# A fused attention and ternary-FFN layer on eight cores: three moves in the order of emission

## The diff under test

Three moves. In phase A the transposes of the normalised tile are emitted at the head of the tile that uses them, that is behind the K transposes of the tile before, and no longer ahead of them. In phase B the row maximum, the exponential and the V matmuls of chunk 0 are emitted before the next tile's Q projection, the other seven chunks behind it as before. In phase C the eight maxima over the GELU's output are emitted at the head of the tail, and no longer each behind its GELU.

```diff
@@ phase A
-                def a_xnT(kt):
-                    emit_tr(xnA[kt % 2], f"xnA{kt % 2}", 8, xnfmA, "xnfmA",
-                            lambda j: j * 128, f"A{kt}.xn", per_chunk=True,
-                            ev_alt=True)
-
                 def a_pe(kt):
                     xn, xntok = xnA[kt % 2], f"xnA{kt % 2}"
...
+                    emit_tr(xn, xntok, 8, xnfmA, "xnfmA", lambda j: j * 128,
+                            f"A{kt}.xn", per_chunk=True, ev_alt=True)
                     for wi, (bks, wsb, wtok, btok, brows) in enumerate((
...
-                    if kt + 1 < NT_K:
-                        a_xnT(kt + 1)
                     emit_tr(kro, "kro", 8, big0, "big0",
                             lambda j, kt=kt: j * S + kt * 128, f"A{kt}.k",
                             ev_alt=True)
@@ phase B
-                def stage2(qt):
+                def stage2(qt, kcs=range(8)):
...
+                    if 0 in kcs:
+                        v_op(... reduce_max(stc(10), st2[:, 8:16]) ...)
+                        s_op(... stc(11) = -INV_SCALE * stc(10) ...)
-                    for kc in range(8):
+                    for kc in kcs:
...
                         drip_weight_work(0, 1)
+                    if 7 not in kcs:
+                        return
...
+                    stage2(qt, kcs=range(1))
                     if qt + 1 < NT_Q:
                         stage1_pe(qt + 1)
-                    stage2(qt)
+                    stage2(qt, kcs=range(1, 8))
@@ phase C
-                    v_op(lambda e, hc=hc: e.reduce_max(      # in c_mid, behind gelu hc
...
             def c_tail(tt):
+                for hc in range(8):
+                    v_op(lambda e, hc=hc: e.reduce_max(
+                            st2[:, 8 + hc:9 + hc], hbuf[:, hc * 512:(hc + 1) * 512],
                             axis=AX.X, apply_absolute_value=True),
                          [f"hbuf#{hc}"], [f"hm{hc}"], f"C{tt}.hm{hc}")
```

More of the change, by code:

```diff
@@ L510, in build_nc @@
                 a_lnops(0)
-                a_xnT(0)
                 for kt in range(NT_K):
@@ L695, in emit_scores @@
                         drip_weight_work(1, 0)
-                def stage2(qt):
+                def stage2(qt, kcs=range(8)):
                     xin, xtok = xinB[qt % 2], f"xinB{qt % 2}"
[L699 to L706, removed]
-                    for kc in range(8):
+                    if 0 in kcs:
+                        v_op(lambda e: e.reduce_max(stc(10), st2[:, 8:16],
+                                                    axis=AX.X),
+                             [f"smx{kc}" for kc in range(8)], ["qM"],
+                             f"B{qt}.rmax")
+                        s_op(lambda e: e.activation(out=stc(11), in_=stc(10),
+                                                    func=AF.Identity,
+                                                    scale=-INV_SCALE),
+                             ["qM"], ["ebias"], f"B{qt}.eb")
+                    for kc in kcs:
                         bk_i = kc % 4
@@ L984, in c_mid, with c_tail @@
                          f"C{tt}.g{hc}")
+            def c_tail(tt):
+                for hc in range(8):
                     v_op(lambda e, hc=hc: e.reduce_max(
-                            st2[:, 8 + hc:9 + hc],
-                            hbuf[:, hc * 512:(hc + 1) * 512],
+                            st2[:, 8 + hc:9 + hc], hbuf[:, hc * 512:(hc + 1) * 512],
                             axis=AX.X, apply_absolute_value=True),
                          [f"hbuf#{hc}"], [f"hm{hc}"], f"C{tt}.hm{hc}")
-            def c_tail(tt):
                 v_op(lambda e: e.reduce_max(stc(CQ + 15), st2[:, 8:16], axis=AX.X),
```

## What the kernel has to compute

```python
xn = _layernorm(x, axis=-1)                       # x: (4, 4096, 1024) f32
# attention, one head of width 1024
q = xn @ Wq.T + bq;  k = xn @ Wk.T + bk;  v = xn @ Wv.T + bv
q = q * t + rotate_every_two(q) * t               # t: sin/cos table
k = k * t + rotate_every_two(k) * t
probs = softmax(einsum('bsh,bth->bst', q, k) / sqrt(512))
attn = einsum('bst,bth->bsh', probs, v)
# FFN, hidden width 4096, activations to 8 bits per row, weights to -1, 0, 1
h = layernorm(xn, gamma, beta)
h = gelu(qlinear(h, w1, b1))                      # act_quant(h) x weight_quant(w1)
ffn = qlinear(h, w2, b2)
x = x + attn + ffn
```

## The kernel as it stood

| what | value |
|---|---|
| time, median of 2 runs | 2860.32 us (2860.17 to 2860.47) |
| the profiled execution, its own time | 2851.93 us |
| its span on the slowest core | 2850.4 us |
| cores' spans | 2830.3 to 2850.4 us |
| PE busy | 1808.5 us (63%) |
| DVE busy | 1382.8 us (49%) |
| ACT busy | 1056.4 us (37%) |
| phase A tiles, 60 to 540 us | PE 349.18, DVE 198.05, ACT 134.19 us busy, clock 0.88 |
| phase B, 540 to 1620 us | PE 739.37, DVE 417.58, ACT 473.64 us busy, clock 0.86 |
| phase C, 1640 to 2850 us | PE 706.55, DVE 752.44, ACT 436.87 us busy, clock 0.78 |

### Its profile

The page is one execution under the profiler, slowest core; times in us unless marked ns, Lnnn a source line. Parts: engine busy times, 40 slices in busy tenths (PEclk is TensorE's granted clock), DMA queues, the critical chain, the costliest instruction groups (busy, mean ns, idle before and its releaser), DMA issues. The chain is left out here.

```text
span 2850.4 us, 32264 instructions; the slowest of 8 cores (2830.3 to 2850.4 us)
## 1 busy us (share of the span) xinstructions
PE 1808.5 (63%) x7652; PEld 702.1 (25%) x7652; DVE 1382.8 (49%) x2220; ACT 1056.4 (37%) x2813; POOL 142.8 (5%) x265
## 2 busy tenths in 40 slices
PE   0088888867665665777776703666666666666666
PEld 0033333322222222222232201222222222222222
DVE  2344444423332333444444305666666666666664
ACT  0033333324443443444545403333343334334332
POOL 0000000000000000111111102000000000000000
PEclk9988888878888887889999956777777778878788
DMA  3211111112222322343443271000000000000000
GB/s 105 92 53 56 56 56 56 56 45 87 84 85 70 93 90 88 114 128 124 137 145 110 82 258 38 23 23 23 23 23 23 23 23 23 23 23 23 23 16 16
DMA packets 53102, 187.88 MB, mean 66 GB/s; under 512 B 7467, under 2 KB 7599, under 8 KB 51894
## 3 DMA queue, kind: packets, MB, share of 16 engines
q0 software_dynamic: 29280, 100.73, 10.8%
q1 hardware_dynamic: 23638, 85.08, 9.6%
HBM read 152.17 MB, written 33.55 MB: 65 GB/s over the span
## 5 line engine op out<-in xcount | busy, mean ns | idle before, releaser
L969 PE MATMUL ps<-big,xqfm 128*128 128x512 bf16 x1024 | 271.9, 413 | 92.8 <-ACTq L180 92.8
L680 PE MATMUL ps<-big,qfm 128*128 128x512 bf16 x1024 | 253.8, 407 | 111.8 <-ACTq L180 91.5
L732 PE MATMUL ps<-big,pT 128*128 128x512 bf16 x1024 | 266.2, 406 | 44.3 <-ACTq L180 44.2
L1031 PE MATMUL ps<-big,hqfm 128*128 128x512 bf16 x1024 | 281.0, 437 | 0.0
L349 ACT COPY hqfm<-psT 128x128 bf16<-128x128 bf16 x512 | 136.3, 266 | 340.5 <-PE psT L339 295.3
L339 PE MATMUL psT<-identb,nhq 128*128 128x128 bf16 x512 | 87.7, 230 | 237.0 <-DVEq L180 180.5
L723 ACT COPY pT<-psT 128x128 bf16<-128x128 bf16 x512 | 136.3, 266 | 136.8 <-PE psT L717 79.2
L468 PE MATMUL ps<-wk_mix,xnfmA 128*128 128x512 bf16 x512 | 175.1, 503 | 0.0
L680 PEld LDWEIGHTS ps<-big,qfm 128*128 128x128 bf16 x1024 | 101.7, 102 | 251.9 <-issue 157.2
L969 PEld LDWEIGHTS ps<-big,xqfm 128*128 128x128 bf16 x1024 | 95.7, 103 | 229.8 <-issue 151.5
L339 PE MATMUL psT<-identb,xnA 128*128 128x128 bf16 x256 | 37.7, 221 | 177.4 <-ACTq L180 159.3
(11 more groups left out here) (151 smaller groups left out, 2430.8 us busy)
## 6 DMA issues: line engine op xcount, KB each, us to landing
wch<-w1T POOLq DMA_DIRECT2D x64, 512.0 KB, 4.9
wch<-w2T POOLq DMA_DIRECT2D x64, 512.0 KB, 4.3
xinA<-x_full SPq DMA_DIRECT2D x32, 512.0 KB, 3.5
schi<-sck_hi SPq DMA_DIRECT2D x32, 256.0 KB, 2.7
xinB<-x_own SPq DMA_DIRECT2D x16, 512.0 KB, 5.1
partial<-outB POOLq DMA_DIRECT2D x16, 512.0 KB, 6.6
w1q_sp<-wst POOLq DMA_DIRECT2D x32, 256.0 KB, 2.5
w2q_sp<-wst POOLq DMA_DIRECT2D x32, 256.0 KB, 2.4
```

The lines of the kernel that those rows point to most:

```text
L680: t_op(lambda e, ej=ej, kc=kc, bk_i=bk_i, qf=qf: e.matmul(ps_[bk_i][:], qf[:, ej * 128:(ej + 1) * 128], big0[:, ej * S + kc * 512:ej * S + ...
L732: e.matmul(ps_[bk2][:], pT[sub][:], big1[:, kt64 * H + half * 512: kt64 * H + half * 512 + 512], start=first, stop=(kt64 == 31)),
L969: t_op(lambda e, dj=dj, hc=hc, bk_i=bk_i: e.matmul(ps_[bk_i][:], xqfm[:, dj * 128:(dj + 1) * 128], big0[:, dj * FF + hc * 512:dj * FF + hc ...
L1031: e.matmul(ps_[bk2][:], hqfm[:, hj16 * 128:(hj16 + 1) * 128], big1[:, hj * H + half * 512: hj * H + half * 512 + 512], start=(hj == 0), st ...
```

## On the chip

Change in run time: +2.3%.

The changed kernel takes 2922.66 us (median of 9 runs, 2919.02 to 2929.84) against 2858.04 us for the kernel before (median of 8 runs beside it): plus 64.6 us, ratio 1.0229 with a 95% interval of 1.0210 to 1.0248. It is slower, by a little over 2%. The forecast was 2909 us, within 2872 to 2935. Executions in which one die was over 1% longer than the other at a lower granted clock are left out of every median here: two of six of the kernel with the move of phase A alone, and one of the kernel before in each of the two sets of rounds of the experiments.

What follows compares the result with a forecast made beforehand. PE was taken to set the pace in phase A, VectorE to run from job to job in phase C, and phase B to wait on VectorE and DMA-paced quantisation. 2860 + 25 + 6 + 18 = 2909 us, 2872 to 2935 in 8 of 10 cases.

Steps and rivals of the forecast that it cites:

- Phase A, forecast 25 us: Phase A: all eight slow K copies now stand before the next matmuls, exposing about 0.8 us a tile, 25 us in 31 tiles.
- Phase B, uncovered exponential: Phase B, first transposes of the probabilities: PE idles some 4.6 us instead of 3.76; net plus 0.4 us, 6 in 15 tiles.
- Phase B, later quantisations: Phase B, eight tiles: second quantisation behind the Q projection's VectorE work, later ones some 2.2 us late; plus 18 us.
- Phase C, forecast 0: Phase C: VectorE runs from job to job; the move swaps maxima and quantisation and leaves their sum, 0 us.
- The other side: Phase B: earlier first quantisation empties VectorE's queue, eight waits of 5.29 us go, minus 42 us; with phase A's 25, 2843 us.

## Review

### Why the prediction was right in direction and short in size

The main cause of the measured loss of 64.6 us is that two moves left slow work of ScalarE and VectorE in front of what PE waits for. In phase A the copies of the K transposes, which alternate between ScalarE and VectorE, now stand in full ahead of the next tile's matmuls: phase A grew from 447.1 to 475.2 us, by 28 us. In phase B the exponential of the first chunk was put where its input isn't ready: in the tiles in which VectorE sums the FFN's weights, the row maximum stands behind those sums and the waits for their loads, and with the Q projection no longer there to fill the time PE idles 13.44 us where it idled 8.09 (one tile's row), for some 26 us in all. Another 16 us come from the tiles in which VectorE quantises those weights.

- **Phase A, forecast 25 us: right.** The argument was that the K copies take 0.41 us each since they share a dependency name, that only half of them used to stand ahead of the matmuls, and that all eight would now. The stretch from the first transpose to the first K matmul grew from 4.08 to 4.91 us, by the forecast 0.8 us. Phase A grew by 28.1 us, and with this move alone the kernel took 23.7 us more (2881.52 us). With a name per column block, phase A took 423.4 us in the old order and 422.5 us in the new one: the shared name is the cause, and the order matters only through it. Of the 28.1 us the 31 steps of 0.8 us make 25; where the other 3 lie was not traced.
- **Phase B, uncovered exponential, forecast 0.4 us a tile and 6 us in all: the step that failed.** The sum held that the last chunk's maximum ends 1.7 us behind the scores and that PE would idle 4.6 us where it had idled 3.76. (The difference of these two is 0.8 us a tile; how it became 0.4 was not said.) They were read in a tile with quantisations and taken for all. In such tiles the idle time came out as said, 4.5 to 5.2 us. In the tiles with weight sums the row maximum starts 10 to 12 us behind the scores, and PE idled 13.44 us. The time from the scores' end to the second chunk's transposes grew from 19.3 to 23.6 us in that tile, and the stretches of phase B up to its seventh output by 4.3 + 21.4 us, where the forecast had about 3. With five of a tile's eight sums put behind the V matmuls the new order took 372.9 us for the six periods from the first output to the seventh, against 372.6 for the old one. A second tile's rows, from the first half of phase B, would have shown it: the kernel before already idled 8.09 us at that place.
- **Phase B, later quantisations, forecast 18 us: right in mechanism, its size helped by luck.** The second quantisation was said to start 4.5 us later, at the Q projection's end, and the others, and with them the scores of the next tile, to follow 2.2 us late. Measured from the scores' end, the second started 16.5 us behind it instead of 12.5, and the product that frees the output's PSUM buffers 45.9 us instead of 43.1: 4.0 and 2.8 us later. The wait of the third score chunk for VectorE grew from 0.6 to 5.3 us on one core to 4.1 to 7.0 us. The other term of these tiles, the forecast loss by the uncovered exponential, was a gain: the second chunk's transposes came 0.5 us earlier. The two misses are of opposite sign, and the nine periods grew by 15.7 us, 0 to 3 us each. With two quantisations ahead of the Q projection and none behind the last chunk the stretch took 526.6 us, less even than the 544.4 us of the kernel before.
- **Phase C, forecast 0: right.** VectorE has the same operations back to back in either order, 13.84 and 13.91 us from the first to the last, and the stage took 1024.9 and 1024.7 us, though PE's idle time before the transposes of the quantised GELU output grew by 35.6 us. PE idled less before the transposes that stand ahead of these: 0 instead of 3.55 us in the tile looked at.
- **The other side.** The strongest way to end not slower was that the earlier first quantisation would empty VectorE's stream in time. The prediction priced it at eight waits of 5.29 us, 42 us. But 5.29 us was the longest of the eight: on the core that was read they come to 20.3 us, so not even half of that was there to win. The first quantisation did start some 7 us earlier, but the second started 4.0 us later and the rest followed it. With the second early too, and the last chunk's left out, the nine periods took 33.5 us less than in the changed kernel.

The total missed by 13.7 us, 2922.7 against 2909, and the chance of 0.60 had gone to a time within 2% of the kernel before, that of 0.36 to what came, plus 2.3%. Of the 71 us by which the median core's profiled span grew the forecast's 49 lack 22: some 23 are missing in the tiles with weight sums and 3 in phase A, and the tiles with quantisations had about 5 too many. The medians of the times differ by less, 64.6 us.

The Trainium skill's page "TensorE: Matmul & The Clock Gate", section "Architectural detail: the array is 16× 32×32, not 1× 128×128", says that ScalarE and VectorE take their queues strictly in order. The trace agrees: in the changed kernel a maximum whose chunk was ready at 1035.70 us started at 1042.29, behind three weight sums that stood ahead of it, two of which began after 1035.70. The Trainium skill's page "ScalarE: Activation LUTs", section "What ACT_TABLE_LOAD costs", gives about 1283 ns for the load of a table and 1380 ns for a drain, 2.66 us in all. The load took 1.28 us here. It started 0.09 us behind the end of the operation before it (1046.10 to 1046.19), and the exponential started 1.29 us after the load's start (1047.48), so here no such drain stands on either side of it.

### What to carry to other kernels

Before moving an operation earlier, look at what stands ahead of it in its engine's stream in each kind of tile, not only at when its inputs are computed: a small operation behind background work and its loads is late (here by about 10 us), and whoever waits for it idles. Put background work where nobody waits for that stream's next operation; here that was behind the V matmuls. And where copies of two engines alternate, give the column blocks that they write separate dependency names, or the two engines take turns. When a wait is multiplied by a number of tiles, read it in several of them: 5.29 us was one tile's, and the eight were 0.6 to 5.3 us.

### What the runs showed that was not expected

- The shared name of the K copies had cost the kernel before as well: with names per block, phase A went from 447.1 to 423.4 us in the old order, 0.76 us a tile, though the stretch ahead of the matmuls shrank by only 4.08 - 3.57 = 0.51 us; where the rest lies was not followed up.
- The periods with weight sums had room in the kernel before too: six of them took 405.2 us, and 372.6 us with five of each tile's sums moved. With both edits together the kernel before went from 2857.78 to 2799.37 us, nearly as far as the change had gone the other way. One of them, the third, took 75.3 us, as PE waited for the scales made of the first 32 sums; with the scales at a tile's end it took 61.9 us.
- The chain of quantisations, which waits for its loads and stores, reacts to its placement: the same 64 jobs cost the changed kernel 33.5 us less when each tile began with two and had none behind the last chunk.
